# Expert loop of a routed MLP: VectorE adds an older result ahead of the up layer's relu instead of behind it

### What is the reference?

```python
routes = jnp.argmax(probs, axis=-1)
xs = xf * pmax[:, None]
out_tok = jnp.zeros_like(xf)
for e in range(E):                       # E = 8, D = 128, FF = 512
    h = jax.nn.relu(xs @ W1[e] + b1[e])
    y = h @ W2[e] + b2[e]
    out_tok = jnp.where((routes == e)[:, None], y, out_tok)
order = jnp.argsort(routes)
return out_tok[order].reshape(b, s, d)
...
h = h + _L1_ffn_ref(_layernorm(h, axis=-1), ...)
```

### What was edited?

In an odd turn t VectorE did the relu of pair t and then added the result of pair t-3. Now it adds the result of pair t-3 and then does the relu. Even turns, the other engines and all waits are as before.

```diff
                         for u in range(n):
                             t = t0 + u
-                            if t % 2 == 1 and t < PAIRS:
-                                hidden(t, entry(dve, e_word, EXP_BITS, u + BACK, EXPERTS - 1))
                             if t >= 3:
                                 add_y(t - 3, entry(dve, e_word, EXP_BITS, u, EXPERTS - 1),
                                       entry(dve, k_word, TILE_BITS, u, TILES - 1))
+                            if t % 2 == 1 and t < PAIRS:
+                                hidden(t, entry(dve, e_word, EXP_BITS, u + BACK, EXPERTS - 1))
```

### What does the profiler show before the change?

How to read it: one execution, slowest core, us unless ns; L and a number is a source line. 1 busy time by engine, 2 the same in 40 slices (tenths; PEclk the granted TensorE clock), 3 DMA queues, 4 the chain that set the end, 5 groups by cost and what they waited for, 6 DMA issues and landing times. The chain is left out here.

```text
span 544.3 us, 10462 instructions
## 1 busy us (share of the span) xinstructions
PE 429.4 (79%) x3107; PEld 397.6 (73%) x3107; DVE 413.7 (76%) x880; ACT 313.8 (58%) x767; POOL 324.8 (60%) x365
## 2 busy tenths in 40 slices
PE   4969989899978887979979956440623799999995
PEld 4969989898867786878878855230513699999994
DVE  6697785464399599999999999999979255655654
ACT  2447666665846565657667655435352566666660
POOL 3645753025397798998988988855425777730000
PEclk9999999999998899889989987655555699999999
DMA  5111070000000010010020020020066466765562
GB/s 158 29 29 29 29 224 1 0 2 1 2 1 0 1 40 1 1 40 0 2 79 0 1 77 2 1 77 0 17 173 185 138 181 199 209 201 164 159 181 81
DMA packets 37316, 36.96 MB, mean 68 GB/s; under 512 B 7228, under 2 KB 26844, under 8 KB 37132
## 3 DMA queue, kind: packets, MB, share of 16 engines
q1 hardware_dynamic: 35612, 32.82, 20.4%
q0 software_dynamic: 1504, 3.08, 2.4%
q10 hardware_dynamic: 144, 0.38, 0.2%
HBM read 27.00 MB, written 9.27 MB: 67 GB/s over the span
## 5 line engine op out<-in xcount | busy, mean ns | idle before, releaser
L1237 PE MATMUL scores_ps<-nT_all 128*128 128x128 f32 x576 | 77.2, 287 | 5.3 <-ACT values L671 3.7
L1237 PEld LDWEIGHTS scores_ps<-nT_all 128*128 128x128 f32 x576 | 73.6, 203 | 7.7 <-ACT values L671 4.3
L1246 PE MATMUL pv_ps<-n_aug,expo 128*128 128x129 f32 x576 | 76.1, 284 | 2.5 <-ACT pv_sb L617 2.5
L1246 PEld LDWEIGHTS pv_ps<-n_aug,expo 128*128 128x128 f32 x576 | 71.9, 200 | 3.6 <-issue 1.9
L484 POOL TENSOR_TENSOR pool_products<-queries_keys 128x1024 f32<-128x1024 f32 x24 | 56.2, 2362 | 10.8 <-ACT values L677 8.1
L1588 PE MATMUL y_ps<-w_now,hidden_T 128*128 128x128 f32 x432 | 59.5, 281 | 2.3 <-DVE y_bias L1759 1.7
L494 POOL TENSOR_TENSOR pool_products<-pool_probs,values 128x1024 f32<-128x1024 f32 x24 | 55.6, 2352 | 8.4 <-DVE pool_probs L1006 8.4
L1578 PE MATMUL hT_ps<-xT_sorted,w_now 128*128 x432 | 58.9, 281 | 0.8 <-ACT w_now L1637 0.8
L1539 POOL DMA_INDIRECT h_all<-expert_rows,source x47 | 47.1, 1003 | 17.0 <-issue 10.2
L608 ACT ACTIVATE expo<-scores_ps,shift_col 128x384 f32<-128x384 f32 x96 | 52.7, 574 | 7.4 <-PE scores_ps L1237 5.4
L1588 PEld LDWEIGHTS y_ps<-w_now,hidden_T 128*128 128x128 f32 x432 | 52.4, 191 | 5.8 <-issue 4.3
(11 more groups left out here) (227 smaller groups left out, 1028.9 us busy)
## 6 DMA issues: line engine op xcount, KB each, us to landing
w_now<-w SPq DMA_DIRECT2D x54, 256.0 KB
expert_rows<-h_all SPq DMA_DIRECT2D x6, 512.0 KB, 4.6
out<-y SPq DMA_DIRECT2D x46, 64.0 KB
x_in<-xT SPq DMA_DIRECT2D x7, 375.0 KB, 3.0
h_rows<-h SPq DMA_DIRECT2D x5, 512.0 KB, 3.2
w_sb<-w SPq DMA_DIRECT2D x1, 2048.0 KB, 8.7
h_all<-expert_rows,source POOLq DMA_INDIRECT x47
tokw_sb<-tok_w SPq DMA_DIRECT2D x3, 192.0 KB, 4.5
```

The lines of the kernel that those rows point to most:

```text
L1237: last = pe.matmul(bank[:, m * P:(m + 1) * P], nT_all[:, l, at:at + P], nT_all[:, l, j * P:(j + 1) * P], start=True, stop=True)
L1246: last = pe.matmul(pv_ps[:, 0:D + 1], expo[l % 2][:, m, :], n_aug[:, l, m, :], start=(m == 0), stop=(m == POS - 1))
```

### What were the times without the change?

| | |
|---|---|
| median of 3 runs | 546.43 us (546.15 to 547.11) |
| profiled execution | 546.07 us, span of the core 544.3 us |
| TensorE matmuls (PE) | 429.4 us busy, 79% of the span |
| TensorE weight loads (PEld) | 397.6 us, 73% |
| VectorE (DVE) | 413.7 us, 76% |
| ScalarE (ACT) | 313.8 us, 58% |
| GpSimd (POOL) | 324.8 us, 60% |
| expert loop, up layer L1578 | 432 matmuls, 58.9 us, 281 ns each |
| expert loop, down layer L1588 | 432 matmuls, 59.5 us, 281 ns each |
| VectorE's relu L1750 | 108, 30.5 us, 344 ns each |
| VectorE's y_bias L1759 | 54, 15.4 us, 286 ns each |

### Faster or slower?

Faster: a run takes 1.1% less time than it did.

| | before | after |
|---|---|---|
| median, timed in turn on one chip | 546.77 us | 540.45 us |
| ratio, 95% interval | | 0.9888 (0.9874 to 0.9903) |
| span of the profiled execution | 544.3 us | 538.6 us |
| first to last start of a down layer | 432.09 to 537.94, 105.85 us | 432.86 to 532.27, 99.41 us |
| last start of a down layer to the end | 6.4 us | 6.3 us |

The kernel became 6.3 us faster (1.1%). In the profiles all of it lies inside the loop, whose down layers now take 6.44 us less from the first start to the last; this profile's loop starts 0.77 us later, which is why the span fell by only 5.7.

A forecast was written before the change was run, and what follows sets the result against it. TensorE was taken to bound the loop, 7.57 us per four turns once 0.35 of waits for VectorE go; 0.22 to 0.35 in 13.5 groups gives 3 to 4.7, likeliest 4.0. Forecast 542.4 us, range 540.4 to 546.2.

The forecast's parts named there:

- the earlier addition fits in while TensorE computes the up layer: In odd turns, the result held back by the relu is added during VectorE's 0.63 us wait; relu begins nearly as early.
- the result behind the word loads gets a turn of slack: At a group's start, the result held up 1.18 us is needed one turn later, so it has 1.9 us more.
- The size: Whole kernel: likeliest gain 4.0 us; faster by over 0.2% given 0.77, within 0.2% 0.13, slower 0.10.
- The sum: Expert loop: a gain of 0.22 to 0.35 us in each of 13.5 groups, 3 to 4.7 us; tail unchanged.
- the loss in four turns: TensorE's down layers: four turns take 7.92 us where 7.57 would do; 0.35 are waits for VectorE, and both should go.
- turns that the forecast had as undisturbed: Expert loop: the last two of the four turns, 3.79 us together, taken as about 1.89 each without waits.
- VectorE's own sum: Four turns: relus, additions and gaps 6.5 us, plus word loads at 0.4 to 1.2, giving 6.9 to 7.7 against TensorE's 7.57.
- The strongest way to a slower run: Word loads cost 1.2 us behind the relu, each relu waits another 0.36; VectorE needs 8.4 per four turns, kernel about 553.

### Why was the prediction right, and where it was too small?

The kernel before lost its time to one wait. TensorE's down layer (the second matmul of a pair of row tile and expert) writes one of two PSUM banks and must wait until VectorE has read the result of two pairs before from it. VectorE came to that read behind a relu, which every other time had itself waited 0.63 us for the up layer, or behind the loads of the packed words (which tell it the pairs' experts and tiles) at the start of a group of four turns. This was forecast, and it is shown as the main cause by a run that kept the old order and gave the down layers a third bank: 540.69 us against 547.09, a ratio of 0.9894 (0.9878 to 0.9911), where the reordering gave 0.9888 (0.9874 to 0.9903). With either, TensorE's weight loads have no idle time left in most of the loop, 75.00 busy of 75 us against 72.33 before. The Trainium skill, "Perfetto Trace Analysis", Matmuls, has matmul groups rotate through different PSUM banks so that the evacuation of one overlaps the matmuls of the next. The trace agrees, with the addition that two banks were not enough for a reader that came late: with a third, the steps between down layers fell from 2.01 and 2.12 us to 1.89 and 1.90.

Point by point:

- That the earlier addition fits in while TensorE computes the up layer: right. VectorE had stood idle for 0.63 us there, and after the change the relu follows the addition without idle time.
- That the result behind the word loads gets a turn of slack: right, and this is the largest part. The down layers that waited for it had lost 3.56 of the 6.49 us in the first 50 steps from one down layer to the next. With the new order only in the odd turns ahead of the loads, which frees this result and the one ahead of it, the kernel took 542.88 us against 547.09; with it only in the other odd turns, 546.17.
- The size: too small, 4.0 us forecast and 6.3 measured; the forecast 542.4 lay 1.95 above the measured 540.45. The sum allowed a gain of 3 to 4.7 us. That the measured time lies within 540.4 to 546.2 all the same, by 0.05 us, is luck: the range was drawn wider than the sum, with no term for what lies beyond it. The mis-sized term is the loss in four turns, taken as 0.35 us from one group. The loop's mean is 0.52 (6.49 us in 50 steps, that is 12.5 groups). In four of the first seven groups VectorE has a pause of some 0.37 us more, which in the kernel before went straight to TensorE, and these groups lost 0.70 to 0.73 us. Part of that fell in turns that the forecast had as undisturbed: the down layers that waited for a result added behind the other relu, in the middle of a group, lost 1.29 of the 6.49 us. In the last turns, whose transposes are done, TensorE's own turn is only 1.79 us while VectorE held it as before, and two groups there lost 0.65 and 0.56.

The timelines of VectorE and of TensorE's weight loads in the kernel before, in a group with the pause, just ahead of the one that the forecast was worked out from:

```profile
487.65 1.13 DVE L1750 TENSOR_SCALAR hidden_T<-hT_ps,b_by_row 128x128 f32<-128x128 f32 x4 [0.37 <-issue]
488.70 0.28 DVE L1759 TENSOR_TENSOR y_bias<-y_ps,b_sb 128x128 f32<-128x128 f32 x1
```

```profile
487.82 0.97 PEld L1578 LDWEIGHTS hT_ps<-xT_sorted,w_now 128*128 128x128 f32 x8
489.09 0.97 PEld L1588 LDWEIGHTS y_ps<-w_now,hidden_T 128*128 128x128 f32 x8 [0.30 <-issue]
```

The relu starts 0.37 us late with no engine to blame, the y_bias behind it ends at 488.98, and the down layer starts 0.11 later, 1.27 us behind its up layer instead of 0.89. Groups of this kind took 8.29 us, the others 7.93. The changed kernel has such pauses too and takes them out of its slack: its down layers start 1.89 or 1.90 us apart all the same.

- VectorE's own sum, forecast as 6.9 to 7.7 us for four turns: right in size, 7.40 in a group without the pause and 7.76 in one with it. But the forecast also took off something for it, 4.0 us instead of 4.7, and nothing was to be taken off: the mean of the two, 7.58, is level with TensorE's 7.58, and the bank's slack of about a turn evens them out.
- The strongest way to a slower run, VectorE short of time (word loads at 1.2 us behind the relu, and each relu held 0.36 us more, for some 553 us), did not come about, but it was near. The word loads left VectorE idle for 0.80 us behind the relu in a group without the pause, and the relus followed the additions without idle time. With one more word load in each group, which costs VectorE 0.62 us, the changed kernel took 548.88 us against 547.09 for the kernel before, slower than it had ever been.

What stays open is where the pause of 0.37 us comes from. It stands in front of an addition, within one or in front of a relu, comes about every eight turns where it can be seen, and no run here was made to find its cause.

### What carries over to other kernels?

Where a fast engine waits for a slower one to free a buffer, look at what the slower one does just before it frees it. Work that may be done later, or that itself waits for the fast engine, belongs behind the release; one more buffer is the other way to the same gain, and tells in one run whether the release is the cause. Take the size of a repeated wait from a sum over the whole loop, by position in the period, and not from one clean period; and compare the slower engine's own sum with the faster one's before expecting more: here they are now level.

### What was not expected of the hardware?

Register loads of packed words are dear for VectorE: 0.62 us for one more, and 1.18 us of idle time in front of the addition that follows two of them when they stand behind an addition. Behind a relu of four instructions it is 0.80 us. So the position of the loads makes a difference of 0.38 us. The Trainium skill, "Perfetto Trace Analysis", DVE / Act Engine Instruction, has the sequencer push an instruction into a queue and go on to decode the next while the engine works, which would let loads behind a long run of queued work begin under it; the 0.38 us would fit that. But an addition behind another addition stands 0.36 us idle without any loads, and one behind a relu does not, which would account for the 0.38 as well; no run here separates the two.
